# Transformer layer on one core: feed-forward stage with rows sent to their two experts' regions by indirect DMA

## The chip, the cores and the metric

The kernel runs on one core of a Trainium2 chip. The metric is the device time of one execution in microseconds (us), the median of several. All numbers are fp32 in memory. TensorE (PE) multiplies in the type fp32r, so each fp32 operand is split into a high and a low part ("_high", "_low") and a product takes three matmuls: high by low, high by high, low by high.

## What is computed

One layer: attention, then a feed-forward part with 8 routed experts (each token uses the two with the highest score) and one shared expert. After each part the input is added and the row is normalized.

```python
x = layernorm(x + attention(x))                       # 4 x 1024 tokens, width 256, 16 heads
scores = softmax(x @ W_router)                        # 8 experts
topk_vals, topk_idx = top_k(scores, 2)
combine = einsum('bsk,bske->bse', topk_vals, one_hot(topk_idx, 8))
h = silu(einsum('td,edh->eth', xf, We_gate)) * einsum('td,edh->eth', xf, We_up)     # hidden 176
routed = einsum('td,te->td', einsum('eth,ehd->etd', h, We_down), combine)
shared = silu(x @ Ws_gate) * (x @ Ws_up) @ Ws_down                                  # hidden 352
x = layernorm(x + routed + shared)
```

## The kernel before

The attention block runs first and leaves its result in `stream`, all 4096 tokens as 32 blocks of 128 rows, in SBUF. A barrier between all engines follows (the end of the `nc.Block` at L397), then `feed_forward` (L783).

`feed_forward` treats the eight experts as one wide layer. The columns of the eight gate matrices (8 x 176 = 1408) and of the shared one (352) stand side by side, 1760 columns in 14 chunks of 128 (`CHUNKS`, the last has 96). The tokens are cut into 8 tiles of 512 (`TILES`, `TILE`). For each tile and each chunk, PE makes the gate product (6 matmuls of 512 columns, `hidden`, L1058), the up product (6 more), for the 11 routed chunks one matmul of a 0/1 matrix `select` with the tile's weights per expert (L1100, `mixP`), and then the down projection of the chunk before (`project_down`, L1067, 12 matmuls of 256 columns), summed in PSUM over all 14 chunks. An expert that a token did not choose is computed too, and its weight is zero.

ACT applies silu (L1147) and makes the high part of the product (L1152). DVE multiplies up by silu (L1209, L1213), for routed chunks multiplies by the weights (L1211), and makes the low part (L1217). The next tile is prepared between the chunks of the current one: bias and statistics (L939 to L950), normalization (L955), transposes (L910), logits (L919), softmax and choice of two in a chain of some 20 short DVE operations (`prepare_dve_pick`), and the transposed weights (L927). GpSimd (POOL) computes the reciprocal roots (L1014, L1269) and the last normalization (L1273), and SyncE (SP) stores each tile (L1048). The engines are ordered by hand, each running its own program in order, with semaphores between them.

```python
def tile(j, p, first, last):
    for c in range(NCH):
        hidden(gateP, gate, c, p)      # waits silu of chunk c-1
        hidden(upP, up, c, p)          # waits the product of chunk c-1
        pe.matmul(mixP[:], select[:, c * P:(c + 1) * P], mixT[p][:])     # c < 11
        project_down(j, c - 1)         # waits the low part of chunk c-1
```

## Time and profile before

| | us |
|---|---|
| median of 3 runs | 2474.0 (2472.99 to 2474.13) |
| span of the profiled execution | 2472.3 |
| attention, to the barrier | 1878.9 |
| feed-forward stage, from the barrier to the end | 593.4 |
| of it one tile of 512 tokens in the steady part | 69.1 |

The profile gives the span of the execution it shows, and no device time of its own for it; the span is 1.7 us under the median. PE is busy for 2408.1 us of the span, DVE for 1736.5, ACT for 1263.6, POOL for 693.9. A busy time of PE is the sum of intervals that overlap, so the pace of matmuls is read from start to start.

### The profile page before, as it was taken

The numbers are of one execution on the slowest core, as the hardware profiler recorded it, in microseconds if no ns is written. First come the engines' busy times: TensorE is split into PE (matmuls) and PEld (weight loads), VectorE is DVE, ScalarE is ACT, GpSimd is POOL, SyncE is SP. The second block draws the span as 40 slices with busy tenths as digits, with TensorE's granted clock in tenths as the row PEclk, the third lists the DMA queues.
The fourth block names the chain that finished last, engine by engine and source line by source line (L and its number), as shares of the span: only waits on it lengthen the run. The fifth ranks groups of instructions, "written<-read, shape, count | busy, mean of one in ns | idle before, by whom it ended". The sixth has DMA issues, their size and how long they took to land. (4 is left out here: it accounts for less than half of the span.)

```text
span 2472.3 us, 47995 instructions
## 1 busy us (share of the span) xinstructions
PE 2408.1 (97%) x14609; PEld 2109.8 (85%) x14609; DVE 1736.5 (70%) x4620; ACT 1263.6 (51%) x2589; POOL 693.9 (28%) x869
## 2 busy tenths in 40 slices
PE   7999999999999999999999999999996999999998
PEld 6889889889999989888989899999995777878886
DVE  5777777777777777777777777777777555555553
ACT  4565555555565655555565555555554333223232
POOL 3333333233333333333333333333333011111100
PEclk9999999999999999999999999999997999999999
DMA  4000000100000001000000100000000000000000
GB/s 137 17 21 21 17 17 21 52 19 18 17 17 21 17 18 52 19 21 17 21 17 21 48 21 18 17 17 21 17 8 30 1 9 10 9 9 9 9 0 18
DMA packets 73308, 53.81 MB, mean 22 GB/s; under 512 B 3936, under 2 KB 73200, under 8 KB 73200
## 3 DMA queue, kind: packets, MB, share of 16 engines
q1 hardware_dynamic: 73200, 52.51, 7.1%
q8 instruction: 51, 0.84, 0.1%
q14 instruction: 57, 0.47, 0.1%
HBM read 48.30 MB, written 4.19 MB: 21 GB/s over the span
## 5 line engine op out<-in xcount | busy, mean ns | idle before, releaser
L707 POOL TENSOR_SCALAR probs<-probs,inverse 128x128 f32<-128x128 f32 (+7 forms) x512 | 384.3, 752 | 826.4 <-DVE inverse L650 826.0
L579 ACT ACTIVATE probs<-banks,shift 128x128 f32<-128x128 f32 (+7 forms) x512 | 380.1, 742 | 255.9 <-DVE shift L644 251.4
L585 ACT ACTIVATE probsT_high<-turnP 128x512 fp32r<-128x512 f32 (+2 forms) x640 | 323.8, 532 | 181.2 <-PE turnP L523 172.5
L654 DVE TENSOR_TENSOR probsT_low<-turnP,probsT_high 128x512 fp32r<-128x512 f32 (+2 forms) x640 | 375.8, 604 | 21.6 <-ACT probsT_high L585 14.3
L523 PE MATMUL turnP<-ident,probs 128*128 128x128 f32 x2304 | 340.2, 273 | 0.0
L641 DVE TENSOR_REDUCE row_max<-banks 128x1 f32<-128x128 f32 (+6 forms) x448 | 307.5, 686 | 0.0
L523 PEld LDWEIGHTS turnP<-ident,probs 128*128 128x128 f32 x2304 | 276.5, 141 | 31.0 <-issue 0.2
L445 PE MATMUL unitP<-probsT_high,v_low 128*128 128x512 f32 (+2 forms) x640 | 252.7, 395 | 3.2 <-DVE probsT_low L654 2.4
L513 PE MATMUL banks<-kT_high,qT_high 128*128 128x512 f32 (+2 forms) x768 | 234.8, 360 | 8.0 <-DVE kT_low L620 5.4
L445 PE MATMUL unitP<-probsT_low,v_high 128*128 128x512 f32 (+2 forms) x640 | 231.3, 361 | 0.0
L445 PE MATMUL unitP<-probsT_high,v_high 128*128 128x512 f32 (+2 forms) x640 | 231.0, 361 | 0.0
L445 PE MATMUL banks<-xT_high,wqk_low 128*128 128x512 f32 x520 | 211.4, 407 | 10.8 <-DVE xT_low L614 10.2
L513 PE MATMUL banks<-kT_high,qT_low 128*128 128x512 f32 (+2 forms) x768 | 221.5, 342 | 0.0
L513 PE MATMUL banks<-kT_low,qT_high 128*128 128x512 f32 (+2 forms) x768 | 221.1, 342 | 0.0
L1152 ACT ACTIVATE hid_high<-work 128x512 fp32r<-128x512 f32 x112 | 70.9, 633 | 273.9 <-DVE work L1211 232.9
L638 DVE CUSTOM_DVE_ANT_0 banks<-banks,maskneg 128x128 f32<-128x128 f32 x512 | 151.5, 296 | 79.4 <-PE banks L513 67.4
L445 PE MATMUL banks<-xT_high,wqk_high 128*128 128x512 f32 x520 | 205.8, 396 | 0.0
L445 PE MATMUL banks<-xT_low,wqk_high 128*128 128x512 f32 x520 | 204.8, 394 | 0.0
L620 DVE SCALAR_TENSOR_TENSOR qT_low<-banks,bias_cols,qT_high 128x512 fp32r<-128x512 f32 x130 | 97.6, 751 | 130.2 <-ACT qT_high L565 130.2
L565 ACT ACTIVATE qT_high<-banks,bias_cols 128x512 fp32r<-128x512 f32 x130 | 89.7, 690 | 139.7 <-PE banks L445 139.3
L620 DVE SCALAR_TENSOR_TENSOR kT_low<-banks,bias_cols,kT_high 128x512 fp32r<-128x512 f32 x130 | 97.6, 751 | 80.8 <-ACT kT_high L565 80.8
L513 PEld LDWEIGHTS banks<-kT_low,qT_high 128*128 128x128 f32 x768 | 135.3, 188 | 19.2
(153 smaller groups left out, 5901.6 us busy)
## 6 DMA issues: line engine op xcount, KB each, us to landing
raw_wqk<-in_L_attn_w_q SPq DMA_DIRECT2D x66, 128.0 KB, 2.2
raw_wqk<-in_L_attn_w_k SPq DMA_DIRECT2D x66, 128.0 KB, 2.3
raw_wv<-in_L_attn_w_v SPq DMA_DIRECT2D x33, 256.0 KB, 2.5
raw_wo<-in_L_attn_w_o SPq DMA_DIRECT2D x32, 256.0 KB, 2.7
x_stage<-in_L_attn_query SPq DMA_DIRECT2D x4, 1024.0 KB, 7.9
stream<-in_L_attn_query SPq DMA_DIRECT2D x4, 1024.0 KB, 6.0
out<-raw_ffn SPq DMA_DIRECT2D x8, 512.0 KB, 2.9
raw_ffn<-in_L_ffn_We_gate SPq DMA_DIRECT2D x2, 704.0 KB, 6.5
```

The costliest lines, as they stand in the source:

```text
L445: made = pe.matmul(dst, a[x][ra], b[y][rb], start=first and j == 0, stop=last and j == 2)
L513: made = pe.matmul(slot[:, at0 + lo:at0 + hi], qT[h][x][:, qi * P:(qi + 1) * P], kT[h][y][:, lo:hi], start=j == 0, stop=j == 2)
L523: made = pe.transpose(turned_block(s)[0][:, (i - first) * P:(i - first + 1) * P], probs[g][:, i, kb * P:(kb + 1) * P], ident[:])
L565: act.activation(dst[:, s["part"] * BANK:(s["part"] + 1) * BANK], slot, ACT.Identity, bias=bias_cols[:, "qk".index(kind), head_at(n, s["he ...
L579: act.activation(probs[quad][:, i, 0:keys], slot[:, at0:at0 + keys], ACT.Exp, bias=shift[:, row:row + 1], scale=SCALE, accum_out=row_sum[: ...
L585: act.activation(high, source, ACT.Copy).then_inc(turn_high, 1)
L620: dve.scalar_tensor_tensor(low[:, r], slot, bias_cols[:, "qk".index(kind), head_at(n, s["head"])], high[:, r].bitcast(F32), ALU.add, ALU.s ...
L638: made = dve.tensor_tensor_reduce(diagonal, diagonal, maskneg[:], 1.0, -3e38, ALU.add, ALU.max, row_max[:, 0, row:row + 1])
L641: made = dve.reduce_max(row_max[:, 1, row:row + 1], slot[:, at0:at0 + qi * P], AX.X)
L654: dve.tensor_tensor(low, source, high.bitcast(F32), ALU.subtract).then_inc(turn_low_done, 1)
L707: pool.tensor_scalar(r, r, inverse[:, row:row + 1], 1.0, ALU.mult, ALU.mult).then_inc(divided, 1)
L1152: act.activation(hid2[c % 2][0][0:m], hid[c % 2][0:m], ACT.Copy).then_inc(hid_high, 1)
```

## The change

Attention stays as it is. `stream` and `x_stage` get two more columns (258 instead of 256), one for the row's weight and one for its destination. The feed-forward stage is written anew:

- **Front, for all 8 tiles of 512** (`front`, `logits`): bias and statistics, normalization by ACT in place in `stream`, transposes on PE, logits, choice of two, now for 1024 tokens at a time (four batches). `rank` counts on PE, with a triangular and an all-ones matrix, which place each token takes among those of its expert; `place` turns that into a row number in `x_disp`, a DRAM buffer with a region of 4224 rows for each expert.
- **Dispatch** (`dispatch`, POOL): for each batch 8 indirect DMAs send 128 rows of 1032 bytes each to the first expert's region, and 8 more send copies (made by ACT, with the second weight) to the second's. 64 indirect DMAs in all.
- **Shared expert** (`shared`): 3 chunks instead of 14 for each tile, same code on the engines. Tiles 0 to 3 run between the fronts, tiles 4 to 7 (`LATE`) behind the routed tiles. Each result is added to `stream`.
- **Table**: when all counts are known, DVE computes for each of 71 tiles of 128 rows (`MOST` = 64 + 7) where its rows start and where its expert's weights stand. SP fills the last tile of each region up with rows of zeros, at places it reads from SBUF into a register (`value_load`).
- **Routed tiles**: for each of the 71, SP loads 128 rows; PE transposes them (2), makes gate and up in one product (6 matmuls of 352 columns), transposes the hidden rows (2, 88 columns each), and projects down (6 matmuls of 256 columns). The weights' address comes from a register that PE reads from SBUF for each tile. POOL sends the 128 result rows by an indirect DMA to `y_rows` in DRAM, two rows for each token.
- **End**: when all results are there, SP loads them tile by tile, POOL adds the two rows of each token, DVE adds that to `stream` and takes the statistics, ACT normalizes, SP stores.

```diff
-                def tile(j, p, first, last):
-                    for c in range(NCH):
-                        hidden(gateP, gate, c, p).then_inc(gate_full, 1)
...
+                def dispatch(b):
+                    if b:
+                        pool.wait_ge(disp_sent[b - 1], 16 * 2 * NB)
...
+                    pool.wait_ge(slots_done, b + 1)
...
+                    for k in range(NB):
+                        pool.indirect_dma_start(x_disp[:], bass.IndirectOffsetOnAxis(ap=slot_index[b % 2][:, 0, k:k + 1], axis=0),
+                                                stream[:, b * NB + k, :], None).then_inc(disp_sent[b], 16)
+                    pool.wait_ge(disp2_cols, b + 1)
+                    pool.wait_ge(disp2_done, b + 1)
...
+                def second_copy(b):
+                    if b == 0:
+                        act.wait_ge(w_low, splits_after(3))
+                    else:
+                        act.wait_ge(disp_sent[b - 1], 16 * 2 * NB)
+                    act.activation(disp2[:, :, 0:D], stream[:, blocks(b), 0:D], ACT.Copy).then_inc(disp2_done, 1)
...
+                sp.wait_ge(tabled, 1)
+                for b in range(BATCHES):
+                    sp.wait_ge(disp_sent[b], 16 * 2 * NB)
+                sp.wait_ge(pads_set, 3)
+                for e in range(E):
+                    end = sp.value_load(run_index[0:1, e:e + 1], min_val=e * REGION, max_val=e * REGION + TOKENS)
+                    sp.dma_start(x_disp[bass.ds(end, P), :], pads[:, e, :]).then_inc(pads_in, 16)
...
+                for i in range(MOST):
+                    if i >= XBUF:
+                        sp.wait_ge(yo_done, i - XBUF + 1)
+                    row = sp.value_load(table_index[0:1, 0, i:i + 1], min_val=0, max_val=SLOTS - P)
+                    sp.dma_start(xr[i % XBUF], x_disp[bass.ds(row, P), :]).then_inc(x_in[i % XBUF], 16)
...
+                rank(0)
+                front("T", 0)
+                shared(0)
+                rank(1)
+                front("T", 1)
+                shared(1)
+                front("F", 4)
+                logits(4)
...
+                row_turn(0)
+                row_turn(1)
+                off = {0: weight_at(0)}
+                for i in range(MOST + 2):
+                    if i < MOST:
+                        gate_up(i, off[i])
+                    if i + 1 < MOST:
+                        off[i + 1] = weight_at(i + 1)
+                    if 1 <= i <= MOST:
+                        hidden_turn(i - 1)
+                    if i >= 2:
+                        routed_down(i - 2, off.pop(i - 2))
+                    if i + 2 < MOST:
+                        row_turn(i + 2)
+
+                for t in range(LATE, TILES):
+                    front("T", t)
+                    shared(t)
...
+                for i in range(MOST):
+                    pool.wait_ge(dest_done, i + 1)
+                    pool.wait_ge(yo_done, i + 1)
+                    pool.indirect_dma_start(y_rows[:], bass.IndirectOffsetOnAxis(ap=dest_index[:, i % XBUF:i % XBUF + 1], axis=0),
+                                            yo[i % YBUF], None).then_inc(y_sent[i % YBUF], 16)
```

The order of each engine shows where the work goes. First PE before, in the middle of a chunk of the steady part: the last three matmuls of the up product, the weights' product, and the first three of the chunk's twelve for the down projection.

```order
L1058 MATMUL upP<-tokT_high,up_low 128x512
L1058 MATMUL upP<-tokT_high,up_high 128x512
L1058 MATMUL upP<-tokT_low,up_high 128x512
L1100 MATMUL mixP<-mixT,select 128x512
L1067 MATMUL yP<-down_high,hid_low 128x256 [waits tile_hid_low]
L1067 MATMUL yP<-down_high,hid_high 128x256
L1067 MATMUL yP<-down_low,hid_high 128x256
```

And PE after, in the middle of a routed tile: the end of the six matmuls for gate and up (into `gateP`), the load of the register for the next tile (`TENSOR_LOAD`), the two transposes of hidden rows, and the start of the six matmuls of the down projection. `ISA` rows compute an address from the register.

```order
L1040 MATMUL gateP<-w_routed,tokT_high 128x352
L1040 ISA
L1040 MATMUL gateP<-w_routed,tokT_high 128x352
L1093 TENSOR_LOAD table_index
L1093 ISA x2
L1109 MATMUL logitB<-ident,raw_ffn 88x128 [waits f_h_low,f_r_hid]
L1109 MATMUL logitB<-ident,raw_ffn 88x128
L1040 ISA [waits f_yo_done,f_h_low]
L1040 MATMUL yP<-w_routed,hid_low 128x256
L1040 MATMUL yP<-w_routed,hid_high 128x256
L1040 ISA
```

Of the 14 chunks per 512 tokens three remain, 71 tiles of the second kind are new, and each of them holds one register load and four places at which PE waits for other engines. Next POOL before, between two tiles.

```order
L1266 TENSOR_SCALAR neg_mean<-moments 128x4 [waits tile_y_moments]
L1267 TENSOR_SCALAR spread<-moments 128x4
L1268 ISA
L1269 TENSOR_TENSOR rstd<-spread,minus_half 128x4 [waits tile_y_spread]
L38 ISA [waits tile_y_rstd]
L1273 TENSOR_SCALAR raw_ffn<-work,neg_mean,rstd 128x256 [waits tile_stored]
L1273 TENSOR_SCALAR raw_ffn<-work,neg_mean,rstd 128x256 x3
L38 REGISTER_ALU
L1012 TENSOR_SCALAR spread<-moments 128x4 [waits tile_tok_moments]
L1014 TENSOR_TENSOR rstd<-spread,minus_half 128x4 [waits tile_tok_spread]
```

And POOL after, around the dispatch of the first batch; `x_stage` is the buffer of the copies for the second expert, `w_routed` holds the experts' weights.

```order
L953 TENSOR_TENSOR w_routed<-raw_ffn,w_routed 128x8x176 [waits f_w_high]
L1560 TENSOR_SCALAR x_stage<-second 128x8 [waits f_slots_done,f_w_low]
L1561 TENSOR_SCALAR x_stage<-stream 128x8
L1564 DMA x_disp<-stream,slot_index 34816x258 x8
L1569 DMA x_disp<-x_stage,slot_index 34816x258 [waits f_disp2_done,f_disp2_cols]
L1569 DMA x_disp<-x_stage,slot_index 34816x258 x7
L1534 TENSOR_TENSOR stream<-stream,bo_rows 128x4x256 x2
L1547 TENSOR_SCALAR neg_mean<-moments 128x4 [waits f_normed,f_tok_rstd,f_tok_moments]
L1548 TENSOR_SCALAR spread<-moments 128x4
L1550 TENSOR_TENSOR rstd<-spread,minus_half 128x4 [waits f_tok_spread]
L1552 TENSOR_TENSOR offset<-neg_mean,rstd 128x4 [waits f_tok_spread]
```

POOL had six short operations per tile; now each batch puts 16 indirect DMAs ahead of the bias and the roots that the next tiles' fronts wait for.

## Rows read from the trace of the kernel before

**Rows 1.** The page: busy time, and the span in 40 slices.

```profile
PE 2408.1 (97%) x14609; PEld 2109.8 (85%) x14609; DVE 1736.5 (70%) x4620; ACT 1263.6 (51%) x2589; POOL 693.9 (28%) x869
PE   7999999999999999999999999999996999999998
PEclk9999999999999999999999999999997999999999
```

**Rows 2.** Windows: start and end, length, busy us of each engine, PEclk, DMA.

```profile
0.00:1878.90 1878.90, 1846.62 (x11609) 1660.55 (x11609) 1399.06 (x3916) 1086.37 (x2318) 633.50 (x784) 1.00 0.09 25
1878.90:1911.40 32.50, 11.93 (x42) 9.12 (x42) 27.56 (x46) 13.14 (x13) 13.68 (x15) 0.57 0.18 56
1949.10:2018.20 69.10, 69.10 (x378) 55.45 (x377) 39.66 (x87) 21.05 (x34) 6.29 (x9) 1.00 0.03 8
```

**Rows 3.** Timeline of PE, one chunk: start, us, line, operation.

```profile
2200.24 0.40 PE L1058 MATMUL gateP<-tokT_high,gate_low 128*128 128x512 f32 x1
...
2202.82 0.40 PE L1058 MATMUL upP<-tokT_low,up_high 128*128 128x512 f32 x1
2203.57 0.38 PE L1067 MATMUL yP<-down_high,hid_low 128*128 128x256 f32 x1
2203.79 0.28 PE L1067 MATMUL yP<-down_high,hid_high 128*128 128x256 f32 x1
2203.90 0.28 PE L1067 MATMUL yP<-down_low,hid_high 128*128 128x256 f32 x1
...
2205.10 0.40 PE L1058 MATMUL gateP<-tokT_high,gate_low 128*128 128x512 f32 x1
```

**Rows 4.** The chain that ended last: start, us, what.

```profile
1949.13 1.69 PE auxP L919 x16
2018.24 1.69 PE auxP L919 x16
```

**Rows 5.** Timeline of PE: transposes in attention, and the last chunk of the kernel.

```profile
1862.73 1.47 PE L523 MATMUL turnP<-ident,probs 128*128 128x128 f32 x12
2458.94 0.28 PE L1067 MATMUL yP<-down_low,hid_high 128*128 128x256 f32 x1
2460.02 0.39 PE L1067 MATMUL yP<-down_high,hid_low 96*128 96x256 f32 x1 [0.80 <-DVE hid_low L1217]
```

**Rows 6.** Groups by line and shape, ACT and DVE: xcount | busy us, mean ns | idle before.

```profile
L585 ACT ACTIVATE probsT_high<-turnP 128x256 fp32r<-128x256 f32 x128 | 48.7, 380 | 25.0 <-PE turnP L523 25.0
L654 DVE TENSOR_TENSOR probsT_low<-turnP,probsT_high 128x256 fp32r<-128x256 f32 x128 | 53.5, 418 | 9.2 <-ACT probsT_high L585 5.6
L932 ACT ACTIVATE tokT_high<-auxP 128x512 fp32r<-128x512 f32 x16 | 9.6, 598 | 13.1 <-PE auxP L910 13.1
L936 ACT ACT_TABLE_LOAD x7 | 9.0, 1283 | 0.1
```

**Rows 7.** Groups by line and shape, POOL.

```profile
L698 POOL TENSOR_TENSOR wqk_low<-raw_wqk,wqk_high 128x512 fp32r<-128x512 f32 x66 | 85.3, 1292 | 5.5
L1259 POOL TENSOR_TENSOR select<-work 16x1408 fp32r<-16x1408 f32 x1 | 3.1, 3138 | 0.1
L1014 POOL TENSOR_TENSOR rstd<-spread,minus_half 128x4 f32<-128x4 f32 x8 | 8.1, 1016 | 0.7
```

**Rows 8.** DMA issues on SP's queue: KB each, us to landing; and one issue.

```profile
raw_wqk<-in_L_attn_w_q SPq DMA_DIRECT2D x66, 128.0 KB, 2.2
x_stage<-in_L_attn_query SPq DMA_DIRECT2D x4, 1024.0 KB, 7.9
out<-raw_ffn SPq DMA_DIRECT2D x8, 512.0 KB, 2.9
1883.95 0.38 SPq L768 DMA_DIRECT2D raw_ffn<-in_L_ffn_We_down  x1
```

**Rows 9.** Windows around changes of the granted clock, columns as in rows 2.

```profile
24.00:30.00 6.00, 5.19 (x24) 3.92 (x24) 3.47 (x20) 3.32 (x10) 1.99 (x4) 1.00 1.09 341
1894.00:1906.00 12.00, 9.11 (x32) 7.59 (x33) 9.38 (x19) 6.72 (x8) 0.00 (x0) 0.50 0.24 74
1907.00:1911.00 4.00, 1.72 (x8) 0.67 (x6) 3.16 (x8) 0.42 (x1) 0.00 (x0) 0.93 0.00 0
1912.00:1916.00 4.00, 4.00 (x11) 3.13 (x10) 1.34 (x2) 1.23 (x2) 0.00 (x0) 0.50 0.00 0
```

More of the change, by code:

```diff
@@ L26 @@
 F32R = mybir.dt.float32r
+I32 = mybir.dt.int32
 ALU = mybir.AluOpType
@@ L790, in feed_forward, with load_piece @@
+def load_piece(sp, i, raw, signals, weights):
+    buffer, at, parts, _ = ffn_pieces(*weights)[i]
+    for dst, src in parts(raw[buffer][:, at:]):
+        sp.dma_start(dst, src).then_inc(signals[i], 16)
+def feed_forward(nc, passed, stream, x_stage, ident, bo_rows, raw, w_in, w_router, weights, out):
     we_gate, we_up, we_down, ws_gate, ws_up, ws_down = weights
@@ L1016, in feed_forward @@
-        PIECES = list(split_pieces(gate, up, down))
-        def raw_view(i, rows, cols, lo, hi):
-            v = raw[i % 4][rows, lo:hi]
-            return v.rearrange("p (c d) -> p c d", d=D) if isinstance(cols, slice) else v
-        def tiles(engine, tile):
-            tile(0, 0, True, False)
-            with engine.Fori(0, (TILES - 2) // 2) as pair:
-                tile(pair * 2 + 1, 1, False, False)
-                tile(pair * 2 + 2, 0, False, False)
-            tile(TILES - 1, 1, False, True)
@@ L1032, in feed_forward @@
-        PIECES = list(split_pieces(gate, up, down))
-        def raw_view(i, rows, cols, lo, hi):
-            v = raw[i % 4][rows, lo:hi]
-            return v.rearrange("p (c d) -> p c d", d=D) if isinstance(cols, slice) else v
+        best, total = sb("best", [P, NB]), sb("total", [P, NB])
+        second = [sb(f"second{i}", [P, NB]) for i in range(2)]
+        hot = sb("hot", [P, NB + 1, E], F32R)
+        upper = sb("upper", [P, P], F32R)
+        ones = sb("ones", [P, P], F32R)
+        posn = [sb(f"posn{i}", [P, NB + 1, E]) for i in range(2)]
@@ new lines, in rank, with three @@
+                def rank(b):
+                    pe.wait_ge(hot_done, b + 1)
+                    flat = hot[:].rearrange("p b e -> p (b e)")
+                    made = pe.matmul(rankP, upper[:], flat, start=True, stop=False)
+                    for s in range(1, NB + 1):
+                        made = pe.matmul(rankP[:, s * E:], ones[:], flat[:, 0:(NB + 1 - s) * E], start=False, stop=s == NB)
+                    made.then_inc(rank_full, 1)
+                def three(dst, a, b, first, last):
+                    for i, (x, y) in enumerate(((1, 0), (0, 0), (0, 1))):
+                        made = pe.matmul(dst, a[x], b[y], start=first and i == 0, stop=last and i == 2)
+                    return made
@@ L1118, in _ @@
-                tiles(pe, tile)
+                    pe.wait_ge(hid_low, SC * t + c + 1)
+                    if c == 0:
+                        if t == LATE:
+                            pe.wait_ge(yo_done, MOST)
+                        elif t:
+                            pe.wait_ge(y_added, t)
+                    for b in range(TT):
+                        made = three(yP[:, b, :], [part[0:m, b * P:(b + 1) * P] for part in hid2[c]],
+                                     [part[0:m, c, :] for part in shared_down],
+                                     c == 0 and b % 2 == 0, c == SC - 1 and b % 2 == 1)
@@ L1157, in _ @@
-                tiles(act, tile)
+                norm(0)
+                act_high(act, 3)
+                norm(1)
+                high("F", 0)
+                high("F", 1)
+                norm(2)
+                norm(3)
+                exps(0)
+                high("F", 2)
+                high("F", 3)
+                act_high(act, 1)
+                second_copy(0)
+                exps(1)
+                high("T", 0)
+                shared(0)
+                second_copy(1)
+                act_high(act, 2)
@@ new lines, in shared, with add_shared @@
+                def shared(t, between=None):
+                    for c in range(SC):
+                        hidden_out(t, c)
+                        if c and between:
+                            between[c - 1]()
+                        hidden_low(t, c)
+                def add_shared(t):
+                    dve.wait_ge(down_full, t + 1)
+                    dve.wait_ge(disp_sent[t // 2], 16 * 2 * NB)
+                    dve.tensor_tensor(tokens(t), yP[:], tokens(t), ALU.add).then_inc(y_added, 1)
```

1053 lines of the change are left out of this document (652 added, 401 removed).

## The prediction

> **What bounds the kernel now.** I read the page first: PE is busy 97% of the span, in every slice but two near nine tenths or more, at the full granted clock except where attention hands over to the feed-forward stage [rows 1]. The windows then split the span [rows 2]: attention takes 1878.9 us and is not touched (PE's order is the same up to its last matmul, and the wider rows of `stream` cost no engine more), so all that can change is the rest, 2472.3 - 1878.9 = 593.4 us. In the steady part PE has no idle time in a tile. The chain of waits runs through PE alone, and its mark, the 16 logit matmuls, comes back after 2018.24 - 1949.13 = 69.1 us [rows 4]. The pace is read from start to start [rows 3]: the first gate matmul starts at 2200.24, the twelfth of 512 columns at 2202.82, so one takes 2.58 / 11 = 0.235 us; one of 256 columns takes 0.12. A chunk is 12 x 0.235 + 12 x 0.12 = 4.2 us, and 4.86 to the next chunk's start with the weights' product. DVE works 39.7 of 69.1 us, ACT 21, POOL 6 [rows 2]. PE's work is the bound, and the change takes most of it away. The question is what comes in its place.
>
> **PE's work afterwards.** Before, the routed part was 11 of 14 chunks on all tokens. After, a routed tile of 128 rows costs 6 matmuls of 352 columns (0.16 us, between the two paces of rows 3) = 0.96, 6 of 256 x 0.12 = 0.71, and 4 transposes x 0.115 (twelve take 1.47 us with the tail of the last [rows 5]) = 0.46: 2.13 us. 71 of them are 151 us; shared chunks are 24 x 4.2 = 101 us. So PE has some 300 us with fronts where it had 590. If only PE counted, the kernel would be near 2180. It will not be, because the new stage has three phases that follow each other, and none runs at PE's pace.
>
> **Phase A: from the barrier to the first routed product, 225 us.** I followed the four engines' orders with the durations of the rows; p is the time POOL is held by one indirect DMA.
> - To the places of the first 1024 tokens, 44 us. The first normalized tile is there at 11 (two bias sums on POOL, 1024 columns at the 2.2 ns a column of L1259 [rows 7] = 2.4 each, constants 2, the root chain 1.9 around the 1.02 us power [rows 7], ACT's normalization 2). Then four times transposes 1, ACT copy 0.6 [rows 6], low part 0.7, 16 logit matmuls 1.7 at the full clock [rows 4] and twice that at half, which the window after the barrier shows (0.57) [rows 2]: 30. Ranks and places 3.
> - Dispatch of batch 0, 16p = 24, then what is queued behind it. ACT's second copy for batch 1 waits until the rows have landed and holds ACT's queue; POOL's bias sums (4.8) and roots (4) for tiles 4 and 5 stand behind the DMAs, ACT's normalization and high parts behind those. PE gets shared tile 1 at 83.
> - Shared tile 1, two fronts, POOL's bias for tile 6 (behind dispatch 1, which ends at 107): shared tile 2 starts at 118. With tile 7's statistics and root, shared tile 3 starts at 161 and ends at 176. Ranks and places: 179. Each shared tile is 13.7 us (3 x 4.2, and 1.0 more for the last chunk, whose down projection waits as at 2460.02 [rows 5]) plus 2 at half clock after a pause.
> - Dispatch of batch 3, nothing beside it: 24.5 and 2.5 to land: 206.
> - SP's eight fills, each a register load and a DMA issue (0.38 [rows 8]), 1.4 together = 11, landing 2.2 [rows 8]; then the first rows' load 3.6, their transposes and copies 2: 225.
>
> The trace has no indirect DMA, so p has bounds from the nearest rows only, and a rival takes what lies beyond them. Below it is bounded by SP's issue of 0.38 us, above by the 2.2 us in which a direct DMA of 128 KB is issued and lands [rows 8] (POOL would then do nothing but wait for it). POOL's own floor for an operation with real arithmetic is 1.02 us for four elements, and 1.29 for 512 [rows 7]; building 128 row addresses is nearer to those, and I take 1.5. Blocks 0 and 3 of the four stand open, so phase A moves by 32 us per us of p; above 1.5 block 1 and 2 stand open too, 64 per us: 189 to 270.
>
> **Phase B: 71 routed tiles, c us each.** Per tile ACT has four operations (176 columns 0.32, three of 256 at 0.38 [rows 6]) = 1.5, DVE three and a tiny one = 1.3 (256 columns 0.42 [rows 6]), POOL p, SP a register load and an issue. All lie beside PE. PE has 2.13 and at four places a wait, after which the next start comes 0.1 us late even when nothing is missing (2203.57 to 2203.79 instead of 0.12 [rows 3]): 2.53. To that comes the register load in PE's own queue. It is in no row. It can hide behind the six matmuls queued before it (0), and at most it is a DMA's 2.2 us [rows 8]. The nearest row is another load that stops an engine, ACT's table load of 1.28 us [rows 6]; with 0.3 of it hidden I take 1.0. c = 3.5, bounds 2.5 to 4.7. 71 x 3.5 = 249, and 5 to fill and drain.
>
> The Trainium skill has a figure for such a load: "DMA: Bandwidth & Descriptors", section "Latency and other measured facts", gives a floor of about 600 ns. No run here shows it yet; by it c would be 3.1 and the sum 28 us less, an estimate.
>
> **Phase C: four shared tiles and the end, 82 us.** Front 1.0, copies 1.5 (PE waits, since the front stands directly ahead of its tile), shared 13.7, 1 for sums of the end put in between on ACT and DVE: 17 x 4 = 68. In place of the 10.6 us after PE's last matmul now [rows 2], more: the load of the last two tiles (1 MB, 7.9 us [rows 8]) may go only after earlier results are stored, then POOL's pair sum 2.4, DVE 3.1, root 1.9, ACT 2, store 2.9 [rows 8]: 14 us behind PE's last one.
>
> **Sum.** 225 + 249 + 5 + 82 = 561 against 593.4: the span ends at 1878.9 + 561 = 2439.5. The median stands 1.7 us above the span, so 2441 us. In general the stage is 312 + 71c at p = 1.5, and the change breaks even at c = (593.4 - 312) / 71 = 3.96.
>
> **Rivals.**
> - Both unknowns are small: the register load is hidden, c = 2.5, p = 1.0. Stage 209 + 178 + 87 = 474, time 2354. For it: PE's queue runs ahead of PE now, the starts in rows 3 leave no gap. Against: a register must be there before the next address is computed.
> - PE falls to the lower clock level (1.2 GHz) in the routed loop. After the barrier it stood at half for 12 us with PE busy 9.1 of 12; after a stretch with 1.7 of 4 busy it was at half again, although the next was full of work; with 5.2 of 6 busy it stayed at full [rows 9]. A routed tile has 2.13 us of array time in 3.5, between these cases. Then c = 2 x 2.13 + 0.4 = 4.66: 225 + 331 + 87 = 643, time 2524, slower. It decides above c = 3.96. The rule of the Trainium skill beside this, "TensorE: Matmul & The Clock Gate", section "A second HAM failure mode: psum-queue depth-cycling", is that short idle times between groups of matmuls can make the clock swing between its levels; half of the loop at each would be 2483.
> - POOL becomes the bound: an indirect DMA costs more than a routed tile of PE, from p = 3.5. At p = 4 phase A is 225 + 64 x 2.5 = 385 and B 71 x 4 = 284: 385 + 284 + 87 = 756, time 2637. For it: POOL is the slowest engine per column in the rows. The Trainium skill's "GPSIMD Engine Reference", section "Performance pitfalls for Q7 kernels", charges some 102 cycles for each read command that fetches one index; 128 of them at the page's 1.2 GHz are 10.9 us, and by that estimate the sum would be past 3500. No row here bears on it.
> - The orders of phase A hold each other longer than I followed (POOL and DVE waiting for each other, a landing ahead of ACT's copy): 40 us more, 2481.
>
> **How the numbers follow.** Chances: my forecast (2405 to 2469) 0.38; both small 0.18; within 0.2% of 2474 0.05; lower clock 0.22; POOL's bound 0.12; phase A longer 0.05. Faster by over 0.2%, about what a measurement of this kernel can tell from no change, is 0.56, the same 0.05, slower 0.39. The bounds give 2354 - 20 = 2334 (p = 0.38, c = 2.5) to 1880.6 + 270 + 334 + 87 = 2572. For 8 in 10 I leave out the lower end of the first rival and the worst of POOL's: 2365 to 2590. The forecast's own range is 2405 to 2469.
>
> **What would show it.** Right: 16 indirect DMAs of a batch on POOL in 24 us; the four marks at 44, 83, 179 and 225 us after the barrier; routed tiles 3.5 us apart with PE idle right behind the register load, PEclk 1.00; PE's last matmul some 14 us before the end. Wrong: routed tiles whose first wait is for POOL's send or for SP's load; PEclk of 0.5 in the loop; idle ACT for dozens of us at the second copy; a first routed product later than 250 us after the barrier.

## The result, and the profile after

The changed kernel takes 2362.2 us (2360.95 to 2363.56, 4 runs) where the one before takes 2474.0 (2472.99 to 2474.13): ratio 0.9551, 95% interval 0.9539 to 0.9564, so faster by 4.5%. The prediction was 2441 with a range from 2365 to 2590: the direction was right, the time lies 3 us below the range.

The page of the changed kernel, the lines that answer to [rows 1]:

```profile
PE 2178.9 (92%) x13613; PEld 1958.9 (83%) x13613; DVE 1631.6 (69%) x4544; ACT 1286.0 (55%) x2770; POOL 861.3 (37%) x1040
PE   7999999999999999999999999999999876549984
PEclk9999999999999999999999999999999967669997
```

Attention is the same, as predicted. From 1830 us on PE is no longer full everywhere: its slices fall from eight tenths to four, then two are full, then they fall again. These are the three phases of the prediction. Windows over them (columns as in [rows 2]):

```profile
1878.00:2098.00 220.00, 112.83 (x549) 97.52 (x550) 93.23 (x236) 69.01 (x104) 122.63 (x144) 0.65 0.18 59
2110.00:2250.00 140.00, 140.00 (x1035) 133.76 (x1034) 77.19 (x260) 87.37 (x259) 61.54 (x65) 1.00 0.39 121
2256.00:2345.00 89.00, 63.54 (x325) 52.85 (x324) 52.31 (x99) 30.99 (x58) 35.27 (x35) 0.86 0.40 129
```

PE is half empty in the first phase, at a mean granted clock of 0.65; entirely full at the full clock in the second (the routed tiles); and has waits in the third, at 0.86. The feed-forward stage's first operation is at 1877.6 (1.3 us earlier than before), the first routed product at 2099.8, the first front behind the routed tiles at 2256.4, the end at 2358.9:

| us | predicted | measured |
|---|---|---|
| A, to the first routed product | 225 | 222 |
| B, 71 routed tiles and their drain | 249 + 5 | 157 |
| C, four shared tiles and the end | 82 | 102 |
| stage | 561 | 481 |
| one routed tile (c) | 3.5 | 2.14 |
| POOL per indirect DMA (p) | 1.5 | 1.27 |

The whole error is in B (97 us less), and C gave 20 us of it back. POOL's timeline, the first indirect DMAs of dispatch 0 (start, us, engine, line, operation, idle before):

```profile
1925.68 1.23 POOL L1564 DMA_INDIRECT x_disp<-stream,slot_index  x1 [0.53 <-issue]
1927.21 0.96 POOL L1564 DMA_INDIRECT x_disp<-stream,slot_index  x1 [0.30 <-issue]
1928.48 0.96 POOL L1564 DMA_INDIRECT x_disp<-stream,slot_index  x1 [0.30 <-issue]
```

From start to start it is 1.27 us. Phase A ends on PE like this:

```profile
2097.93 0.66 PE L1089 MATMUL aux<-ident,x_stage 128*128 128x128 f32 x2 [38.26 <-DMA x_stage<-x_disp]
```

PE waited 38 us for the last dispatch, the fills and the first load. And this is a routed tile on PE, from one pair of row transposes (L1089) to the next:

```profile
2180.38 0.38 PE L1089 MATMUL aux<-ident,x_stage 128*128 128x128 f32 x2
2180.52 0.41 PE L1040 MATMUL upP<-w_routed,tokT_low 128*128 x1
2180.77 0.48 PE L1040 MATMUL upP<-w_routed,tokT_high 128*128 x2
...
2181.59 0.39 PE L1109 MATMUL aux<-ident,raw_ffn 128*88 128x128 f32 x2
2181.82 0.38 PE L1040 MATMUL yP<-w_routed,hid_low 88*128 x1
...
2182.61 0.38 PE L1089 MATMUL rankB<-ident,x_stage 128*128 128x128 f32 x2
```

No row has idle time in brackets. The mean over all tiles is read best from POOL's send, once per tile (count, durations in ns, first and last start):

```profile
L1626 POOL DMA_INDIRECT y_rows<-raw_ffn,dest_index x71: 958/959/967, 2108.4 to 2258.0; - x71
```

(2258.0 - 2108.4) / 70 = 2.137 us. PE's sequencer, over all tiles, shows the load that I had priced at 1.0 us:

```profile
L1093 PEldq TENSOR_LOAD <-table_index x71: 296/302/505, 2098.8 to 2250.4; - x71
L1093 PEldq FUSED_REGOPS  x71: 151/151/165, 2099.4 to 2250.8; - x71
```

It takes 0.30 us, with an address step of 0.15 behind it, and almost none of it reaches the array.

### The profile page after: what moved, and what is told of

Same layout as the page of the kernel before. It is cut to its first block and busy times, and to the rows that moved or that the text cites. A ratio compares the mean times of both kernels' runs of the same rounds, so it can differ in the third digit from the quotient of the medians.

```text
span 2358.9 us, 47155 instructions
## 1 busy us (share of the span) xinstructions
PE 2178.9 (92%) x13613; PEld 1958.9 (83%) x13613; DVE 1631.6 (69%) x4544; ACT 1286.0 (55%) x2770; POOL 861.3 (37%) x1040
## 5 line engine op out<-in xcount | busy, mean ns | idle before, releaser
L445 PE MATMUL banks<-wo_high,headT_low 128*128 128x256 f32 x512 | 150.1, 293 | 0.0
```

What stands on the lines that cost most here:

```text
L445: made = pe.matmul(dst, a[x][ra], b[y][rb], start=first and j == 0, stop=last and j == 2)
```

## Experiments on the routed loop

The runs of this section are one execution each, so they are compared by the spacing of the tiles in the trace, a mean over 70 of them. The same loop unchanged gives 2.139 us in norms_later and 2.149 in late6 (both below).

**What does the register load cost?** First it was taken away.

```diff
                 def weight_at(i):
-                    return pe.value_load(table_index[0:1, 1, i:i + 1], min_val=0, max_val=(E - 1) * PER)
+                    return 0
```

> The changed kernel with one thing taken out: PE loads no register in the routed tiles, all 71 use the weights of expert 0 (the choice of weights is left out of the computation). Theory Q (the load runs in PE's sequencer while the array still works off the six matmuls queued before it, so it costs nothing): tiles 2.14 us apart as with it, time 2362 us within 2. Rival L (a part of the load's 0.30 us and of the 0.15 us of its address step is on the path): tiles between 1.7 and 2.05 us apart, time 2332 to 2356.

```profile
L1626 POOL DMA_INDIRECT y_rows<-raw_ffn,dest_index x71: 957/959/967, 2107.9 to 2253.4; - x71
```

Measured 2355.6 us, tiles 2.079 us apart. The load with its address steps costs 0.06 us of a tile, 4 of the 6.6 us by which this kernel is faster. The spacing lies between the two theories, 0.03 us from rival L's 2.05 and 0.06 from theory Q's 2.14, and the time is within L's range: a small part of the load is on the path. But a small part is not a rule, so four loads were added (in `weight_at`, the same `value_load` four more times):

> The changed kernel with four more loads of the same register ahead of each of PE's loads (five per tile). One load with its steps takes 0.30 + 0.15 + 0.02 = 0.47 us of the sequencer, five take 2.35. Theory Q: the cover is what is queued ahead, at most the six matmuls of 1.07 us, so about 1.3 us of the 2.35 stand open: tiles 3.4 us apart (3.2 to 3.7), PE idle ahead of the hidden rows' transposes, time about 2362 + 71 x 1.3 = 2454. Rival L (each load costs the path its full length): tiles 2.14 + 4 x 0.47 = 4.0 apart, 2496. Rival D (the queue is deep enough to cover all): 2.14 apart, 2362. The prediction's own price of 1.0 us per load would make 6.1 us per tile, 2645.

In a tile of this kernel PE's timeline has

```profile
2302.43 0.39 PE L1111 MATMUL aux<-ident,raw_ffn 128*88 128x128 f32 x2 [2.52 <-issue]
```

Measured 2545.9 us, tiles 4.67 apart: above the 3.4 of theory Q and above rival L's 4.0. PE waits 2.5 us for its own sequencer ("issue"), and the granted clock falls to 0.71 in the loop. From one load's start to the next it is 0.62 us, more than the 0.47 of its parts. A theory with a fixed cover of 0.56 us fitted none, one and five (5 x 0.62 - 0.56 + 2.08 = 4.62); two loads, together and apart, tested it.

```diff
 # loads2: in weight_at
+                    pe.value_load(table_index[0:1, 1, i:i + 1], min_val=0, max_val=(E - 1) * PER)
 # loads2_apart: in the loop, behind routed_down(i - 2, ...)
+                    if i + 1 < MOST:
+                        weight_at(i + 1)
```

> The changed kernel with one more load of the same register directly ahead of PE's load: two per tile at one place. The runs so far gave 2.08 us per routed tile with no load, 2.14 with one, 4.67 with five, and in the last one the loads start 0.62 us after each other. Theory C (at one place about 0.56 us of the sequencer's time are covered by the matmuls queued ahead, and everything beyond is open): 2 x 0.62 - 0.56 = 0.68 open, tiles 2.08 + 0.68 = 2.76 us apart, time 2362 + 71 x 0.62 = 2406. Rival (loads are cheap until many stand together, or the lower clock made the five dear): tiles below 2.4 us apart, time below 2380.

> The changed kernel with one more load of the register per routed tile too, but at another place, between the down projection and the transposes of the next rows: the same two loads, apart. Theory C (each place has a cover of its own, the six matmuls of 0.12 us queued ahead): 0.06 us open at each, tiles 2.20 us apart, time 2366. Rival (what counts is the sequencer's time per tile, so that two loads cost the same wherever they stand): as with two together, 2.76 us and 2406.

```profile
L1627 POOL DMA_INDIRECT y_rows<-raw_ffn,dest_index x71: 954/958/970, 2109.8 to 2305.3; - x71
```

```profile
L1628 POOL DMA_INDIRECT y_rows<-raw_ffn,dest_index x71: 958/959/968, 2110.8 to 2305.7; - x71
```

The first is loads2 (2410.5 us, 2.79 per tile), the second loads2_apart (2408.2 us, 2.78). Together they cost what theory C expected (2.76), which its rival expected too; apart, theory C expected 2.20 and is refuted: a second load costs the same 0.65 us at a place of its own. There is no cover for each place; what counts is the sequencer's total per tile. From two to five loads a tile grows by (4.67 - 2.79) / 3 = 0.62 us per load; going back two loads from 2.79 leaves 1.54 us for the 16 matmuls and the address steps. With one load that makes 2.17, and the array alone needs 2.08. So the new theory says that the changed kernel's loop, which looks bound by the array, is just bound by the sequencer, and that less array work would not help it.

```diff
-  w = [wr[:, bass.ds(off + (x * PER // 2 + k * GU), GU)] ...]; made = three(guP[i % 2][:, 0:GU], ...)
+  w = [wr[:, bass.ds(off + (x * PER // 2 + k * GU), GU // 2)] ...]; made = three(guP[i % 2][:, 0:GU // 2], ...)
-  w = [... c * D), D)] ...]; made = three(ryP[i % 2], ...)
+  w = [... c * D), D // 2)] ...]; made = three(ryP[i % 2][:, 0:D // 2], ...)
 # half_one_load, besides
-                        off[i + 1] = weight_at(i + 1)
+                        off[i + 1] = off[i]
```

> The changed kernel with PE's products of the routed tiles made on half of the columns (176 instead of 352, 128 instead of 256; the other half of each result is left out), with the same count of matmuls, address steps and the one register load: the array has some 0.75 us less to do per tile, the sequencer the same. Two loads per tile cost 2.79 us whether together or apart, five 4.67, none 2.08. Theory N (PE's sequencer has a time of its own per tile, 1.52 us for matmuls and addresses and 0.62 for each register load; it sets the pace where it is above the array's 2.08): with one load it is 2.14, so the tiles stay 2.14 us apart and the time 2362 within 3. Rival A (with one load the array sets the pace): tiles 1.4 to 1.6 us apart, time 2310 to 2324.

> As with half of the columns (products of the routed tiles on 176 and 128 columns, the other half left out), and PE loads the register once for all tiles instead of once for each (all tiles use the weights of the first one's expert; the address steps of gate and up, the same in each tile, fall away too). With half of the columns and a load per tile the tiles stayed 2.16 us apart. Theory N (the load in PE's sequencer is what held that pace): without it the next bound is ACT's four operations of 1.55 us and its waits: tiles 1.55 to 1.85 us apart, time 2317 to 2340. Rival B (something else holds 2.14: a chain over DVE, ACT and PSUM buffers, POOL's send, SP's load): tiles stay above 2.0 us apart, 2350 or more.

```profile
L1626 POOL DMA_INDIRECT y_rows<-raw_ffn,dest_index x71: 957/962/971, 2110.0 to 2261.0; - x71
```

```profile
L1626 POOL DMA_INDIRECT y_rows<-raw_ffn,dest_index x71: 955/959/967, 2109.3 to 2229.1; - x71
```

With half of the columns (first row) the tiles are 2.16 us apart and the kernel takes 2364.0: nothing gained from a third of the array's work taken away. With the load taken out as well (second row) they are 1.71 apart, 2331.7 us. Theory N stands. The trace of half_columns says the same: in its 50 tiles between 2115 and 2225 us the weight loads for the hidden rows' transposes wait 17.1 us in all for "issue". The second edit takes away every address step too (the trace has none left in the loop), so the two runs do not share out the 0.45 us between load and addresses, and what holds the tiles at 1.71 is not shown.

The Trainium skill has a case near this one, matmuls alone without register loads: "TensorE: Matmul & The Clock Gate", section "Wait — 56ns, not 53.3ns?", says that the sequencer, where it handles matmuls in microcode, spends about 62 ns on each and becomes the bound when the array's work for one is shorter. By that estimate 16 matmuls are 1.0 of the 1.54 us; no run here measures this share. The address steps are in the changed kernel's trace: eight per tile at 0.046 us each, 0.37 us.

**What does an indirect DMA cost, and does the clock fall?** POOL sent each tile's rows twice and three times, the copies to buffers that nothing reads:

```diff
+                    for again in again_rows:
+                        pool.indirect_dma_start(again[:], bass.IndirectOffsetOnAxis(ap=dest_index[...], axis=0),
+                                                yo[i % YBUF], None).then_inc(y_sent[i % YBUF], 16)
```

> The changed kernel, but POOL sends each routed tile's rows twice (the second indirect DMA goes to a buffer of its own that nothing reads). One indirect DMA holds POOL 0.96 + 0.30 = 1.27 us, two 2.53, more than PE's 2.14. Theory P (POOL's cost is the same for each, and POOL becomes the bound where it passes PE's pace): tiles 2.53 us apart, POOL without idle time, time 2362 + 71 x 0.39 = 2390. Rival (the two overlap in part, or the DMA queues hold each other): tiles still 2.14 apart, 2362, or over 3, above 2420.

> The changed kernel with three indirect DMAs per routed tile instead of one: POOL needs 3 x 1.27 = 3.80 us, so PE has its 2.14 us of matmuls in 3.8, about the pace that the prediction took (3.5). It asks what the clock does there. Theory P: tiles 3.80 us apart, granted clock 1.00 in the loop, time 2362 + 71 x 1.66 = 2480. Rival H (the prediction's: at this pace the granted clock falls to half): the clock of the loop is 0.5 to 0.75 in the windows, tiles 3.8 us apart as long as 2 x 2.14 = 4.28 is hidden, else 4.3 to 4.7, time 2480 to 2545.

Send2 took 2388.4 us, tiles (2287.7 - 2110.6) / 70 = 2.53 apart, as expected to the hundredth. Send3 took 2471.7, tiles (2376.9 - 2111.4) / 70 = 3.79 apart. Its loop, then that of loads5:

```profile
2115.00:2365.00 250.00, 175.13 (x1072) 143.75 (x1070) 70.92 (x263) 81.73 (x265) 189.78 (x198) 0.96 0.43 137
```

```profile
2120.00:2430.00 310.00, 218.54 (x1038) 191.44 (x1037) 80.28 (x257) 96.37 (x259) 61.36 (x64) 0.71 0.18 54
```

With 2.1 us of array work in 3.79 and one idle stretch in each tile (0.9 to 1.7 us in the eight from 2171 to 2198) the granted clock stays at 0.96, so rival H is out, and in a loop like this one the lower level would not have come at the pace that I had forecast. With the same work in 4.67 and one idle stretch of 1.1 to 2.5 us (the four from 2297 to 2312) it is 0.71. The tile's length there needs no lower clock: by the loads alone it would be 1.54 + 5 x 0.62 = 4.64.

## Experiments on the first and the last stage

**Why is the last stage 102 us and not 82?** In the changed kernel ACT at tile 5, then PE at tiles 5, 6 and 7:

```profile
2286.44 2.07 ACT L1292 ACTIVATE x_stage<-stream,offset,rstd 128x256 f32<-128x256 f32 x4 [5.25 <-POOL offset L1552]
```

```profile
2289.81 0.58 PE L1040 MATMUL yP<-shared_down_high,hid_low 128*128 128x256 f32 x1 [3.67 <-DVE hid_low L1410]
2313.85 0.58 PE L1040 MATMUL yP<-shared_down_high,hid_low 96*128 96x256 f32 x1 [5.52 <-DVE hid_low L1410]
2338.32 0.58 PE L1040 MATMUL yP<-shared_down_high,hid_low 96*128 96x256 f32 x1 [5.15 <-DVE hid_low L1410]
```

ACT's normalization of a finished tile stands ahead of the copy of hidden values that PE needs, and itself waits for moments and root. Two edits tried single causes: the normalizations one place later (at tiles 6 and 7 too), and the loads freed from SP's order.

```diff
 # norms_later, ACT
-                shared(5, [lambda: final_norm(0), lambda: None])
+                shared(5, [lambda: None, lambda: final_norm(0)])
 # eight_loads: eight buffers in the routed weights' space, all loads ahead of all stores
-        yb = [raw[i][:, 0:TT * 2 * D]... for i in range(2)]
+        yb = [wr[:, j * TT * 2 * D:(j + 1) * TT * 2 * D].bitcast(F32)... for j in range(TILES)]
```

> The changed kernel, only ACT's order of the last stage is another: the final normalizations stand one place later between the shared tiles' operations, so that the first is behind the third chunk's silu of tile 5 and not behind the second's. Theory O (the last stage is 20 us longer than predicted because ACT's copies for PE stand behind a normalization that waits up to 5.25 us for POOL's root): tiles 5 and 6 on PE take 17 to 18 us instead of 20.8 and 22.7, PE's last matmul comes 6 to 9 us earlier, the end 3 to 9 us earlier: 2353 to 2359. Rival S (the end is set by the loads of 1 MB and the stores behind each other on SP's queue, the late normalization holds them instead): PE is earlier, the end is not: 2360 to 2366.

> The changed kernel with the end's eight loads of result rows (1 MB each) going to buffers of their own in the routed weights' space, all issued at once behind the routed tiles, instead of two buffers whose loads stand between the stores on SP's queue. Theory W (the last stage's extra 20 us come from ACT's normalizations that stand ahead of its copies for PE and wait for sum, moments and root, which wait for loads): ACT's wait of 5.25 us falls below 3, the last matmul comes 3 to 8 us earlier, the tail shrinks from 16 to 12 to 14: time 2348 to 2357. Rival V (only the order on ACT and POOL matters, the loads were in time): 2360 to 2363.

Norms_later took 2367.0 us (ratio to before 0.9574, 0.9558 to 0.9590), eight_loads 2363.1 (0.9551, 0.9535 to 0.9567): 5 us slower, and the same. With the first the wait of 3.67 us on PE was gone and one of 3.98 stood at the next chunk; the second left ACT's 5.25 as it was, so loads were not what that normalization waited for. Theory O and theory W both failed; rival V's number came. Next, the pair sums on DVE, and the whole end put behind the tiles:

```diff
 # pair_dve, in DVE's final_sum
+                    dve.wait_ge(yb_in[j % 2], 16 * (j // 2 + 1))
+                    dve.tensor_tensor(yb[j % 2][:, :, 0:D], yb[j % 2][:, :, 0:D], yb[j % 2][:, :, D:2 * D],
+                                      ALU.add).then_inc(y_pair, 1)
 # end_behind, ACT (DVE alike)
-                shared(5, [lambda: final_norm(0), lambda: None])
+                shared(5)
```

> The changed kernel with one piece of the end moved from POOL to DVE: the sum of each token's two result rows (1024 columns, 2.35 us on POOL; DVE takes 1.2 us for such a sum). In the trace a DVE operation of 0.69 us that meets this sum on POOL takes 2.77, 2.24 and 1.86 us, one of 1.21 takes 2.38. Theory K (these collisions and POOL's root behind the pair sum make the last stage long): they are gone, the last stage is 5 to 12 us shorter, 2350 to 2357. Rival M (the stage is long because ACT and DVE do the end's work ahead of copies and low parts that PE waits for): DVE has 1.2 us more in each slot, PE's waits stay at 3 to 4 us, time 2360 to 2368.

> The changed kernel with nothing of the end between the four last shared tiles: all sums, moments and normalizations of the eight tiles come behind them on DVE and ACT. It measures the four tiles alone, and the end alone. Theory M (what the end's work between the tiles costs PE is the stage's surplus): the four tiles take the predicted 17 us each, PE's last matmul comes 68 to 70 us behind the last routed product instead of 87, and the end behind them is a chain of 5.3 to 7.3 us per tile for eight tiles, 45 to 58: stage 113 to 128, time 2373 to 2388. Rival K (the tiles are slow by themselves): 80 us or more for the four.

Pair_dve took 2360.6 us (0.9549, 0.9534 to 0.9565). The collisions between DVE and POOL were real in the trace and are gone; the time is 1.6 us lower, within the scatter, and PE's wait of 3.67 is still there. End_behind (one execution) took 2383.5. Its first and its last front on PE, and windows over tile 7, first in end_behind, then in the changed kernel:

```profile
2257.78 1.04 PE L1013 MATMUL aux<-ident,stream 128*128 128x128 f32 x8
...
2307.85 1.04 PE L1013 MATMUL aux<-ident,stream 128*128 128x128 f32 x8
```

```profile
2307.85:2324.20 16.35, 13.96 (x82) 11.65 (x80) 8.06 (x12) 4.72 (x8) 0.00 (x0) 1.00 0.00 0
```

```profile
2316.58:2341.10 24.52, 17.96 (x81) 14.87 (x80) 14.47 (x28) 8.65 (x16) 9.82 (x9) 0.78 0.39 126
```

Left alone, a tile takes 16.4 to 17.2 us and the four are over after 66.5, as predicted (68). In the changed kernel they take 84.7 (2256.4 to 2341.1). The surplus of 18 us comes with the end's work between the tiles, which I had put at 1 us each; rival K (slow tiles) is out. Not all of it is waiting. The granted clock is 1.00 in all four tiles of end_behind and 1.00, 0.92, 0.86 and 0.78 in those of the changed kernel, and PE is busy for 63.0 us of them instead of 56.3: an estimate from these windows is 12 us of waits and 7 of matmuls at the lower clock that came with the waits. All the same the interleaving pays: with the end behind the tiles the stage is 124 us.

**Is PE's wait of 38 us worth anything?** Shared tiles 4 and 5 moved there (PE alone shown; with two tiles left behind the loop, ACT and DVE also do the end's sums and normalizations at later places), alone and with the eight loads:

```diff
-    LATE = 4
+    LATE = 6
                 rank(3)
+                for t in range(4, LATE):
+                    front("T", t)
+                    shared(t)
```

> The changed kernel with shared tiles 4 and 5 moved from behind the routed tiles to the place ahead of them, where PE now waits 38.3 us (dispatch of the last batch, SP's fills, the first rows' load); two shared tiles remain behind. Theory F (the idle time takes both tiles of 17 us, the first routed product is at most 3 us later): 102 us of the last stage become 62 to 68, where now the eight loads of 1 MB at 5.9 us each set the pace: time 2322 to 2330. Rival S (the last stage was never bound by PE but by those loads, the pair sums and the stores): the stage stays at 80 to 90, time 2340 to 2350. Rival G (the tiles delay tabulation, the fills or dispatch): the first routed product comes 5 us or more later, and the gain is the smaller by that.

> Both edits: shared tiles 4 and 5 ahead of the routed tiles, and the eight loads into buffers of their own. With the first alone the last stage takes 84 us, 65 of them a chain from load to load: each 1 MB load stands behind the store of an earlier tile on SP, and from its issue to the next one's it is 6.1 landing, 2.4 pair sum, 1.2 sum, 1.8 moments, 1.7 root, 2.1 normalization. Theory W: that chain is gone, POOL's 4.3 us per tile (pair and root) and PE's two shared tiles of 17 us set the stage, 55 to 62 us; time 2316 to 2325. Rival V (the DMA queues serve eight loads no faster than they were served): 70 us or more, 2332 and above.

Late6 took 2345.5 us (0.9485, 0.9469 to 0.9501): 17 less than the changed kernel, half of what theory F expected. PE took the two tiles into its wait. The first routed product came 5.0 us later (2104.8 instead of 2099.8, so rival G has a part), the first front behind the loop 3.4 later, and the last stage fell from 102 to 84: rival S. With the eight loads it is 2339.1 (0.9455, 0.9440 to 0.9471), stage 77. Here the loads did count, by 6 us; but neither stage is the 55 to 68 us expected, and the second run falls where rival V put it. Behind PE's last tile the end goes at 5.25 us per tile, and POOL has no idle time in it: the pair sum takes 2.35, the root and its three short operations the rest, of which the first takes 1.23 instead of 0.20 beside DVE's sum. So it is POOL's own work that sets this pace.

**What sets the first stage?** All_three reorders it, on top of late6_eight. The core of the edit, condensed, on POOL and PE:

```diff
 # POOL: statistics of tiles 4 to 6 ahead of the first dispatch, tile 7 behind it
+                add_bias(4); rstd_of(3); add_bias(5); rstd_of(4); add_bias(6); weight_low(pool, 1); rstd_of(5)
                 dispatch(0)
 # PE
-                rank(1); front("T", 1); shared(1); front("F", 4); logits(4); front("F", 5); logits(5)
+                rank(1); front("F", 4); logits(4); front("F", 5); logits(5); front("T", 1); shared(1)
 # dispatch: its first eight DMAs ahead of the wait for the landing of the dispatch before
```

> Both edits and the first stage in another order: POOL makes bias sums and roots of tiles 4 to 6 before the first dispatch, in the 20 us where it has nothing to do, all low parts of weights but two are DVE's, fronts 4 and 5 stand ahead of shared tile 1 and fronts 6 and 7 ahead of tile 2, and a dispatch waits for the landing of the one before only ahead of its second half. Theory S (the first stage of 223 us is a chain of four dispatches of 21 us with statistics, roots and low parts between them on POOL's queue; with these away the dispatches follow at about 24 us): places of batch 3 at 120 us behind the barrier instead of 184, last dispatch ends at 145 to 152, but five to six shared tiles of 17 us then fill PE until 170; the first routed product at 168 to 182 instead of 223, time 2262 to 2285. Rival R (each dispatch waits for its places, because DVE or ACT is late): gain below 20 us over the two edits alone, about 2300 or more.

It took 2306.8 us (0.9328, 0.9312 to 0.9343): 32 less than late6_eight, a larger gain than rival R's 20, but not the 2262 to 2285 expected. Two rows stand out, one on POOL, and PE's first one of the routed tiles:

```profile
2012.82 1.37 POOL L1574 DMA_INDIRECT x_disp<-x_stage,slot_index  x1 [19.04 <-ACT x_stage L1196]
```

```profile
2071.51 0.66 PE L1085 MATMUL aux<-ident,x_stage 128*128 128x128 f32 x2 [0.56 <-DMA x_stage<-x_disp]
```

I had put ACT's copy of batch 2 behind shared tile 2, and the second half of the third dispatch waited 19 us for it. That held the dispatches, as rival R said in kind. But the second row says that it can hardly have held the routed tiles: PE's own shared tiles ended at 2070.95, and it waited only 0.56 us more for the rows. The last run mends the first row (its diff is against all_three) and takes the pair sums to DVE:

```diff
                 exps(3)
+                second_copy(2)
                 high("T", 2)
-                shared(2, [lambda: None, lambda: second_copy(2)])
+                shared(2)
```

> The three edits together, mended after their trace: there the second copy of batch 2 on ACT stood behind shared tile 2 and held POOL 19.0 us in the third dispatch, and the slots of batch 2 came 6.5 us late. Now ACT makes the second copies as soon as the dispatch before has landed, low parts of weights on DVE stand behind the fronts, the pads' step behind the last dispatch, and the pair sums are DVE's. Expected: third dispatch without the 19 us, last one ends about 2037 instead of 2053, first routed product 2056 to 2066 instead of 2073; last stage 60 to 70 us instead of 76: time 2306.8 less 8 to 16 less 6 to 16, 2275 to 2293. If the second copy only passes its wait on to the normalizations behind it on ACT: 2300 or more.

Measured 2302.8 us (0.9316, 0.9300 to 0.9331), the fastest here, 2.5% below the changed kernel, but not the 2275 to 2293 expected: it is only 4 below all_three, and the intervals of the two overlap. The last dispatch ended at 2044 instead of 2054 and the last stage shrank to 71 us, and yet the routed tiles began at 2074, no earlier than in all_three: PE's own shared tiles ended at 2072, as good as where they had ended in all_three, and rows loaded since 2057 waited for them. So PE sets the start of the loop here and had all but set it in all_three. Its longest wait behind shared tile 0 is ahead of the logits of tile 4, 7.0 us in all_three and 8.0 in best; how many tiles should stand ahead of the loop in this order was not tried.

## Why the prediction was right or wrong

- **What bounds the kernel, and attention untouched:** right.
- **PE's work in a routed tile, 2.13 us:** near the 2.08 measured in no_register, but by luck in part, for the 2.08 hold 0.19 us of late starts (next point) and the matmuls alone are 1.9. The parts: in a tile of it gate and up take 1.05, down 0.77, and each pair of transposes 0.14 where twelve in [rows 5] had suggested 0.23.
- **"At four places a wait, 0.1 each":** mis-sized. In the tile shown two of them appear (2180.52 to 2180.77 and 2181.82 to 2182.04 instead of 0.16 and 0.12). These 0.19 us are balanced by the shorter transposes, in the sum of 2.08.
- **"With 0.3 of it hidden I take 1.0" for the register load:** this is the step that failed. It costs 0.06. The analogy to ACT's table load [rows 6] took it that the array stands still during the load; the runs show a sequencer with a total of its own, 1.54 us per tile and 0.62 for each load, of which only what passes the array's 2.08 is paid. Together 0.94 for the load, 0.21 for the waits and 0.18 for the transposes make 1.33 of the 1.36 us by which c was too large; 71 times 1.36 is the 97 us. Also the lower bound of 2.5 was none, because it took the waits as certain. The bounds of the whole went down to 2334; the range ended at 2365, 3 us too high, because it left out the lower end of the first rival.
- **The Trainium skill's figure:** "DMA: Bandwidth & Descriptors", section "Latency and other measured facts", gives 600 ns as the floor of such a load. The load's own row is 0.30 us, below that floor, but what a further one adds to a tile is 0.62, near it. The figure was good for the price of the second load, and by it the sum would have been 28 us lower, nearer to the measured time and still too high: the first load's price depends on how much room the sequencer has.
- **Phase A, 225 us:** right as a whole (222), and at the marks: places of batch 0 at 47 (44 predicted), shared tile 1 at 81 (83), places of batch 3 at 184 (179), last rows landed at 207 (206). Part of this is luck. p was 1.27 instead of 1.5, and the gain of 3.5 us in each open dispatch went to other things: for batch 3 to DVE's chain behind POOL's weight parts (below). The eight fills took 8.05 us instead of 11. And the 30 us for the first four tiles do not follow from the terms given, which come to 16 to 23; 30.6 were measured, since a tile has two copies and two low parts and the transposes took 1.94 to 1.97 us at the lower clock.
- **Phase C, 82 us:** the tiles themselves right (end_behind), the 1 us for the end's work between them wrong by 18 us over the four tiles, some 7 of it by the lower clock, the tail 18 instead of 14.
- **Rounding:** 1878.9 + 561 is 2439.9, not 2439.5, with no effect on the forecast.
- **Rivals:** "both small" gave 2354 and comes nearest (chance 0.18), from 209 + 178 + 87 where 222 + 157 + 102 was measured: its total is close because its errors cancel. POOL as bound is excluded at one send per tile and appears at two, at 2.53 us, as 2p says. "GPSIMD Engine Reference" of the Trainium skill, section "Performance pitfalls for Q7 kernels", would have made one indirect DMA 10.9 us by 102 cycles for each index; it takes 0.96, so that rule does not describe this operation. The lower clock was not tested at its own price: the granted clock was 1.00 in the routed loop as it is, 0.96 at 3.79 us per tile and 0.71 at 4.67, where the register loads account for the tile's length. It did come in phases A and C. Phase A did not run 40 us longer.

## What to carry to other kernels

A step on an engine's sequencer is not priced by its duration but against the sequencer's total per turn of the loop: under the array's time it is free, above it each load's 0.62 us counted in full, at both places tried. To find which of two nearly equal resources is the bound, take work from one of them alone; the trace showed PE 100% busy in the loop with the load and without. And work put between another engine's operations to fill gaps costs what it waits for, and the lower clock that may come with the waits, not what it takes: here 1 us per tile was planned and 6 for each of three tiles paid; it was still better than doing it behind.

## What the hardware showed beyond that

An indirect DMA of 128 rows of about 1 KB holds POOL for 0.96 us and 0.30 of issue, lands after 2.5 us (median of 32), and two or three per tile take two or three times the 1.27 (2.53 and 3.79 us). Some in the dispatches took 1.06 to 1.39.

A short operation on DVE can stand for as long as POOL's. From the changed kernel, DVE and then POOL:

```profile
2041.50 4.53 DVE L1343 TENSOR_TENSOR pick<-pick,order 128x64 f32<-128x64 f32 x1
```

```profile
2041.44 4.50 POOL L953 TENSOR_TENSOR w_routed<-raw_ffn,w_routed 88x2048 fp32r<-88x2048 f32 x1
```

Elsewhere in the chain the same DVE operation takes 0.22 us. The Trainium skill, "SBUF — State Buffer", section "🔬 SBUF: two separate sides", says that DVE and GpSimd share a port pair that one of them holds for a whole instruction while the other is blocked; the two rows agree. A chain of some twenty such operations met it twice in batch 3 (the other time for 2.81 us), and was 7 us longer.
